# A four-layer hybrid network on one core: the spectral stage reordered, GpSimd's conv preparation moved, two biases as a weight row

**Trace summary.** The page is one execution under the profiler, slowest core; times in us unless marked ns, Lnnn a source line. Parts: engine busy times, 40 slices in busy tenths (PEclk is TensorE's granted clock), DMA queues, the critical chain, the costliest instruction groups (busy, mean ns, idle before and its releaser), DMA issues.

```text
span 507.7 us, 10002 instructions
## 1 busy us (share of the span) xinstructions
PE 437.9 (86%) x3990; PEld 324.8 (64%) x3990; DVE 282.7 (56%) x913; ACT 195.0 (38%) x293; POOL 123.2 (24%) x164
## 2 busy tenths in 40 slices
PE   5747697898776799889999998899998979999997
PEld 4646455565563567555666666566665657999996
DVE  8951564696673435432364739767465682543522
ACT  1602153332022243413535633554533346645541
POOL 6911296440113022100000102001005241240500
PEclk9878888899897989958999999999988998999999
DMA  8500450000000000000000000000000000000000
GB/s 205 103 1 5 68 113 1 1 1 0 1 0 1 1 0 1 1 1 1 1 1 1 3 0 4 1 0 3 2 1 1 1 1 1 1 17 4 13 17 17
DMA packets 13646, 7.59 MB, mean 15 GB/s; under 512 B 11130, under 2 KB 13242, under 8 KB 13498
## 3 DMA queue, kind: packets, MB, share of 16 engines
q1 hardware_dynamic: 13602, 6.96, 6.1%
HBM read 6.17 MB, written 0.79 MB: 14 GB/s over the span
## 4 chain that ended last, share of the span: by engine, by line
PE 65%; DVE 20%; POOL 5%; issue 5%; ACT 4%; DVEq 0%; POOLq 0%
PE psum L1083 8%; PE psum L1074 7%; PE psum L939 5%; PE psum L856 4%; PE psum L914 3%; PE psum L976 3%; PE psum L714 3%; DVE arena L1532 3%; PE psum L745 3%; PE psum L875 3%; DVE stats L1262 3%; PE psum L794 2%; PE psum L963 2%; DVE normed L1281 2%; PE psum L844 2%
## 5 line engine op out<-in xcount | busy, mean ns | idle before, releaser
L1677 POOL TENSOR_SCALAR moments<-moments 128x4 f32<-128x4 f32 (+1 forms) x35 | 8.0, 229 | 273.8 <-DVE moments L1266 273.8
L1532 DVE TENSOR_REDUCE arena<-psum 128x2 f32<-128x256 f32 x96 | 48.8, 550 | 29.4 <-PE psum L943 29.4
L1214 ACT ACTIVATE arena<-psum 128x1536 f32<-128x1536 f32 x24 | 34.8, 1451 | 65.0 <-PE psum L981 65.0
L939 PE MATMUL psum<-arena 32*128 32x256 f32 (+1 forms) x384 | 46.3, 360 | 6.1 <-DVE arena L1532 5.7
L1083 PEld LDWEIGHTS psum<-e_w,hidden 128*128 128x128 f32 x384 | 45.1, 192 | 1.2
L1083 PE MATMUL psum<-e_w,hidden 128*128 128x96 f32 x384 | 44.9, 274 | 0.0
L1251 ACT ACTIVATE hidden<-psum,e_b 128x512 f32<-128x512 f32 x48 | 32.3, 687 | 31.5 <-PE psum L1074 31.3
L1281 DVE TENSOR_SCALAR normed<-X,moments,rstd 128x96 f32<-128x96 f32 x90 | 30.3, 440 | 21.1 <-POOL rstd L1680 21.1
L1659 DVE SCALAR_TENSOR_TENSOR X<-psum,gates,X 128x96 f32<-128x96 f32 x64 | 15.9, 311 | 43.9 <-PE psum L1083 43.9
L1680 POOL TENSOR_TENSOR rstd<-moments,exponent 128x4 f32<-128x4 f32 (+1 forms) x35 | 36.5, 1042 | 2.9
L939 PEld LDWEIGHTS psum<-arena 32*128 32x128 f32 x384 | 26.1, 191 | 15.0 <-DVE arena L1532 9.4
(11 more groups left out here) (207 smaller groups left out, 919.6 us busy)
## 6 DMA issues: line engine op xcount, KB each, us to landing
arena<-in_spec_w SPq DMA_DIRECT2D x2, 702.0 KB
e_w<-in_L_ffn_w SPq DMA_DIRECT2D x8, 144.0 KB, 3.8
X<-in_x SPq DMA_DIRECT2D x4, 192.0 KB, 3.4
out_x<-X SPq DMA_DIRECT2D x4, 192.0 KB, 1.9
const_b<-in_const_b SPq DMA_DIRECT2D x1, 592.0 KB, 13.5
const_a<-in_const_a SPq DMA_DIRECT2D x1, 354.5 KB, 3.0
mlp_w<-in_L_conv_mlp_w SPq DMA_DIRECT2D x2, 144.0 KB, 10.4
qw<-in_L_ffn_W SPq DMA_DIRECT2D x2, 144.0 KB, 5.3
```

The lines of the kernel that those rows point to most:

```text
L939: nc.tensor.matmul(banks[e][:, q0:q0 + n], q_t[rows, j % 2, col0 + q0:col0 + q0 + P], k_t[rows, j % 2, col0:col0 + n], start=not q0, stop= ...
L1214: nc.scalar.activation(probs_t[:, i % 2], psum[:, 2:2 + STRIPS, 0:384], ACT.Exp).then_inc(group_drained["t"], 1)
L1532: ins = nc.vector.tensor_reduce(nmax[:, i % 2, t, 64 * h + HD:64 * h + HD + 33:32], psum[:, 0:2, cols], AX.X, ALU.max, negate=True)
```

**Starting point.**

| | before |
|---|---|
| median time | 510.76 us (509.5 to 512.02, 2 runs) |
| the profiled execution | 509.54 us, span 507.7 us |
| TensorE matmul / VectorE / ScalarE / GpSimd busy | 437.9 / 282.7 / 195.0 / 123.2 us |
| mean granted TensorE clock | 0.936 of full |

**Task.**

```python
# L0: spectral mixing, then an MLP
xn = layernorm(x)
xf = rfft2(xn, axes=(1, 2)).reshape(B, 16, 9, 8, 12)          # 8 blocks of 12 channels
o1 = einsum('bhwni,hwnio->bhwno', xf, w1) + b1                # complex, a matrix per frequency
xs = irfft2(relu(o1.real) + 1j * relu(o1.imag))
x  = x + xs + gelu(layernorm(xs) @ mlp_w1 + mlp_b1) @ mlp_w2 + mlp_b2
# L1: depthwise 3x3 convolution on 192 channels, exponential averages in four directions, MLP
local = conv3x3_depthwise(layernorm(x) @ w_in + b_in, k_conv)
mixed = 0.25 * (lr + rl + tb + bt of local) + local
x = x + (layernorm(mixed) @ w_out + b_out)
x = x + gelu(layernorm(x) @ w1 + b1) @ w2 + b2
# L2: causal attention without a projection bias, binarised feed-forward
# L3: causal attention with b_proj, then 4 experts of which the best 2 are mixed
```

**Modification.**

- ScalarE, and not VectorE, clears the padding rows of the first weight block, and clears the two conv padding buffers there and then (before: GpSimd, late). The buffers and the tap matrices move to a part of the arena that the spectral stage does not use; the transposed spectrum moves to `hidden`.
- The gains are computed after the second chunk of the first norm, ahead of the third; the constants they read are loaded after the second input chunk.
- Four transform banks each for VectorE and ScalarE (before: five and three), and 20 idle matmuls before the spectral ones (before: 12).
- GpSimd negates the second weight block after the first norm has been applied to all chunks, clears most padding rows after the folding, and builds the tap matrices before the norm of xs. The taps arrive in one load, laid out by the host.
- An inverse bank holds half the images of one token half (before: half the output channels of one token half), so two banks are enough for the norm of two chunks.
- VectorE adds xs to X, chunk by chunk, in the update (before: GpSimd).
- The biases of L1's w_out and L3's projection become row 96 of weights padded to 128 rows, against a row of ones; their GpSimd additions are gone.

```diff
@@ -449,21 +450,21 @@
         spec_w = [ar([POS, BINS]) for _ in range(2)]
         spec_x = ar([2, POS, GB, B])
         spec_o = ar([BS, POS, 2], 2 * 32)
-        spec_ot = ar([KT, BS, 2 * 32], KROWS)
+        spec_end = ar.at
+        spec_ot = hidden[:, :, :, :].rearrange("p a k n -> p (a k n)")[:, 0:KT * BS * 2 * 32].rearrange(
...
         mixed = ar([TILES, INNER])
...
         probs_t = ar([2, STRIPS, 384])
         o_raw = ar([2, QT_W])
...
+        ar.at = max(ar.at, spec_end)
+        tap_diag = ar([2, PE_TAPS, P])
+        pad = [ar([LEAD + B * IMG + 1]), ar([LEAD + B // 2 * IMG + 1])]
         qy1, qh = hidden[:, 0], hidden[:, 1]
         qmax, qmax1, qrec, qdiag = (sb("qmax", [P, 2, QG]), sb("qmax1", [IMGS, len(GAMMA_SEQ)]),
...
-        SPEC_DVE, SPEC_ACT = (1, 3, 4, 6, 7), (0, 2, 5)
-        BIASED = (L0B, L1A, L1B, A3)
+        SPEC_DVE, SPEC_ACT = (1, 3, 5, 7), (0, 2, 4, 6)
+        BIASED = (L0B, L1B)
...
         def inv_out(h, j):
-            return xs.rearrange("p (b h) (n o) -> p h o n b", h=HALVES, o=BS)[:, h, OH * j:OH * j + OH]
-
-        L0_DMAS, L1_DMAS, L2_DMAS, Q_DMAS, L3_DMAS = 6, 18, 5, 4, 12
+            return xs.rearrange("p (b h) (n o) -> p h o n b", h=HALVES, o=BS)[:, h, :, :, IB * j:IB * j + IB]
+
+        def inv_bank(ps):
+            return ps[:, 0:IB * C].rearrange("p (o n b) -> p o n b", o=BS, b=IB)
+
+        L0_DMAS, L1_DMAS, L2_DMAS, Q_DMAS, L3_DMAS = 6, 14, 3, 4, 12
         col = lambda v: v.rearrange("(p o) -> p o", o=1)
...
@@ -803,12 +807,13 @@
             pe.wait_ge(const_b_loaded, 16)
             inverse = [pe_bank(pe, "inv", n) for n in range(2 * HALVES)]
             for k in range(KT):
-                for h in range(HALVES):
-                    for j in range(2):
-                        landed(pe, "spec_t", k, j)
-                        ps, filled = inverse[2 * h + j]
-                        mm = nc.tensor.matmul(ps[:, 0:64 * OH], idft[0:KROWS, k, tok(h)],
-                                              spec_ot[:, k, OH * j:OH * j + OH, :].rearrange("p o m -> p (o m)"),
+                for j in range(2):
+                    landed(pe, "spec_t", k, j)
+                for j in range(2):
+                    for h in range(HALVES):
+                        ps, filled = inverse[2 * j + h]
+                        mm = nc.tensor.matmul(inv_bank(ps), idft[0:KROWS, k, tok(h)],
+                                              spec_ot[:, k].rearrange("p o (n b) -> p o n b", b=B)[:, :, :, IB * j:IB * j + IB],
                                               start=(k == 0), stop=(k == KT - 1))
                         if k == KT - 1:
...
@@ -1100,7 +1107,10 @@
 
 
             act.wait_ge(idle_ready, 1)
-            nc.scalar.activation(idle_act[:, :], idle_w[:, 0:1], ACT.Identity)
+            nc.scalar.activation(spec_w[0][32:64], idle_w[32:64, 0:1].unsqueeze(2).broadcast_to([32, POS, BINS]), ACT.Copy
+                                 ).then_inc(spec_w_zero[0], 1)
+            for v in pad:
+                nc.scalar.activation(v, idle_w[:, 0:1].broadcast_to([P, v.shape[-1]]), ACT.Copy).then_inc(pad_zero, 1)
             act.wait_ge(const_a_loaded, 16)
...
-            for h in range(HALVES):
-                ps, drained = read_bank(act, "inv", 2 * h)
-                nc.scalar.activation(inv_out(h, 0), ps[:, 0:64 * OH].rearrange("p (o n b) -> p o n b", o=OH, b=B),
-                                     ACT.Copy).then_inc(drained, 1)
+            for j in range(2):
+                ps, drained = read_bank(act, "inv", 2 * j)
+                nc.scalar.activation(inv_out(0, j), inv_bank(ps), ACT.Copy).then_inc(drained, 1)
...
                     dve.wait_ge(bias_added, bias_no(l, c))
                 v = X[:, CT * c:CT * c + CT, :]
+                if l == L0B:
+                    nc.vector.tensor_tensor(v, v, xs[:, CT * c:CT * c + CT, :], ALU.add).then_inc(x_plus_xs, 1)
+                    dve.wait_ge(x_plus_xs, c + 1)
                 nc.vector.tensor_tensor(v, ps[:, 0:C * CT].rearrange("p (t c) -> p t c", c=C), v,
                                         ALU.add).then_inc(drained, 1)
...
             nc.vector.memset(idle_w[:, :], 0.0).then_inc(idle_ready, 1)
-            nc.vector.memset(spec_w[0][32:64], 0.0).then_inc(spec_w_zero[0], 1)
             for c in range(CHUNKS):
                 dve.wait_ge(x_loaded[c], 16)
                 moments_of(L0A, c, x_tile(c))
                 if c:
                     scaled(L0A, c - 1, x_tile(c - 1))
-            dve.wait_ge(const_a_loaded, 16)
-            dve.wait_ge(n1_loaded, 16)
-            every = [P, 2, GB]
-            nc.vector.tensor_tensor(block_gain[:, :, :], nmask.unsqueeze(1).broadcast_to(every),
-                                    n1[:, 0].unsqueeze(2).broadcast_to(every), ALU.mult).then_inc(gain_ready, 1)
-            nc.vector.scalar_tensor_tensor(block_dc[:, :, :], nmask.unsqueeze(1).broadcast_to(every), float(TOK) ** 0.5,
-                                           n1[:, 1].unsqueeze(2).broadcast_to(every), ALU.mult, ALU.mult
-                                           ).then_inc(gain_ready, 1)
+                if c == 1:
+                    dve.wait_ge(const_a_loaded, 16)
+                    dve.wait_ge(n1_loaded, 16)
+                    every = [P, 2, GB]
+                    nc.vector.tensor_tensor(block_gain[:, :, :], nmask.unsqueeze(1).broadcast_to(every),
+                                            n1[:, 0].unsqueeze(2).broadcast_to(every), ALU.mult).then_inc(gain_ready, 1)
+                    nc.vector.scalar_tensor_tensor(block_dc[:, :, :], nmask.unsqueeze(1).broadcast_to(every), float(TOK) ** 0.5,
+                                                   n1[:, 1].unsqueeze(2).broadcast_to(every), ALU.mult, ALU.mult
+                                                   ).then_inc(gain_ready, 1)
             scaled(L0A, c, x_tile(c))
             dve.wait_ge(gain_ready, 2)
...
-                ps, drained = read_bank(dve, "inv", 2 * h + 1)
-                nc.vector.tensor_copy(inv_out(h, 1),
-                                      ps[:, 0:64 * OH].rearrange("p (o n b) -> p o n b", o=OH, b=B)
-                                      ).then_inc(drained, 1)
-            for k in range(2 * HALVES):
-                landed(dve, "inv", k)
-            norms(L0B, range(CHUNKS), lambda c: lambda t: xs[:, CT * c + t, :])
+            for j in range(2):
+                ps, drained = read_bank(dve, "inv", 2 * j + 1)
+                nc.vector.tensor_copy(inv_out(1, j), inv_bank(ps)).then_inc(drained, 1)
+                chunks = range(CHUNKS // 2 * j, CHUNKS // 2 * (j + 1))
+                if j:
+                    for c in range(chunks[0]):
+                        scaled(L0B, c, xs_tile(c))
+                for k in range(2):
+                    landed(dve, "inv", 2 * j + k)
+                for c in chunks:
+                    moments_of(L0B, c, xs_tile(c))
+            for c in chunks:
+                scaled(L0B, c, xs_tile(c))
 
             ps, drained = read_bank(dve, "signprep", 0)
...
+                        wait_normed(pool, *last)
                         value_columns()
                         head_columns()
                 bias_after(*last)
@@ -1727,7 +1738,7 @@
...
+            wait_normed(pool, L0A, CHUNKS - 1)
             pool.wait_ge(block_w_loaded[1], 16)
             dst, src = spec_w_copy(1, 0)
...
-            for v in PADDED:
+            for v in normed_t:
                 nc.gpsimd.memset(v[C:P], 0.0).then_inc(pad_rows, 1)
-            pool.wait_ge(pad_rows, len(PADDED))
+            pool.wait_ge(pad_rows, len(normed_t))
             for n in range((2 * NF - 1) // PPB + 1):
                 landed(pool, "spec", n)
...
             nc.gpsimd.tensor_copy(kept[:, :, :, 0, 1], folded[:, :, :, 0, 0]).then_inc(spec_folded, 1)
             pool.wait_ge(spec_folded, 3)
+            for v in PADDED[len(normed_t):]:
+                nc.gpsimd.memset(v[C:P], 0.0).then_inc(pad_rows, 1)
+            pool.wait_ge(pad_rows, len(PADDED))
             pool.wait_ge(const_b_loaded, 16)
             nc.gpsimd.tensor_copy(ident_b[:, :], ident).then_inc(bf_ready, 1)
             nc.gpsimd.tensor_copy(mask_b[:, :], cb("mask")).then_inc(bf_ready, 1)
-            rstds(L0B)
-            for k in range(2 * HALVES):
-                landed(pool, "inv", k)
             pool.wait_ge(l0_loaded, 16 * L0_DMAS)
             for c in range(CHUNKS):
-                x = X[:, CT * c:CT * c + CT, :]
-                nc.gpsimd.tensor_tensor(x, x, xs[:, CT * c:CT * c + CT, :], ALU.add).then_inc(x_plus_xs, 1)
-                pool.wait_ge(x_plus_xs, c + 1)
                 add_bias(L0B, c)
-
-            for v in pad:
-                nc.gpsimd.memset(v, 0.0).then_inc(pad_zero, 1)
-
-            pool.wait_ge(l1_loaded, 16 * L1_DMAS)
+            for n in range(SBANKS):
+                landed(pool, "spec", n)
+            pool.wait_ge(kcol_loaded, 16)
             for k in range(2):
                 for n in range(PE_TAPS):
```

(70 more changed lines are left out.)

7 lines of the change are left out of this document (1 added, 6 removed).

**Effect.**

| | before | changed |
|---|---|---|
| median time | 512.6 us (10 runs, 503.0 to 515.7) | 490.1 us (11 runs, 482.9 to 495.7) |
| the profiled execution | 509.5 us, span 507.7 | 482.9 us, span 480.9 |

The account below looks back on a forecast made before the run. The first 100 us were taken as bound by a chain through VectorE, GpSimd and TensorE, not transfers. 8.0 + 2.8 + 1.2 + 3.05 - 0.6 + 0.5 = 15 us gave 496 us, range 490 to 502.

Parts of the forecast that it names:

- First stage: Before the spectral matmuls (start 32.66 us): freed normalisation 6.0 us plus one bank fewer for VectorE 2.0 us, together 8.0 us.
- the freed normalisation: Last input chunk: with GpSimd's negation waiting, VectorE's normalisation should end near 14.1 instead of 20.10 us, 6.0 us sooner.
- the fourth bank that ScalarE takes over: First stage: VectorE empties four banks, not five, at two operations of 1.0 us each, 2.0 us; ScalarE can absorb it.
- Inverse: Banks hold half the images, so moments of two chunks overlap the last matmuls; first normalised chunk some 2.8 us sooner.
- Clock in the first MLP: TensorE idles less before its first MLP matmuls, where six take 4.43 us and later ones 2.84: perhaps 1.2 us.
- Wait at the conv's entry: TensorE, done at 82.01 us, transposes at 85.06 because GpSimd's tap matrices hold back a normalisation: 3.05 us return.
- VectorE's added additions: Conv entry: they cost about 0.6 us in the chain before the third chunk.
- The eight additions of biases: GpSimd's eight fewer additions of 1 us may give 0.5 us; the two bias rows cost no matmul.
- The feared way to a slower kernel: TensorE at half clock through spectral stages and first MLP adds 11 + 22 us, 529 us; slower by over 2%: 0.02.

**Why the prediction was right, and where its sum was too small.**

**The cause.** The spans of the two traces differ by 26.8 us, in two nearly equal parts. TensorE is idle for 13.7 us less (56.1 instead of 69.8), and it is busy for 13.1 us less (424.8 instead of 437.9) with the same work and eight idle matmuls more, at a mean granted clock of 0.967 instead of 0.936.

Most of the idle time went because GpSimd's work was moved away from VectorE's norms. In the kernel before, GpSimd negated a weight block while VectorE normalised the last input chunk, and four operations that need 1.05 us took 6.98; later its queue held a power of the conv's first norm back until the pads were cleared and the tap matrices built. With that one negation moved behind the norm and nothing else changed, the kernel before starts its spectral stage 5.8 us sooner (26.84 instead of 32.66) and takes 507.3 instead of 511.0 us. With the additions, pads and tap matrices put back behind the norm of xs, TensorE waits 4.19 us at the conv's entry, and the changed kernel starts its conv at 87.2 instead of 78.9 us; 1.7 us of this is an inverse that ran at a lower clock before any of that work.

By the Trainium skill, SBUF — State Buffer, section "Who interferes with whom", VectorE in a two-port mode and GpSimd exclude each other for a whole instruction, and whichever was first keeps the ports. The traces agree that one waits for the whole instruction of the other: in the kernel before VectorE's last three operations are over only behind the negation and the copy that follows it, at 20.10 us, and with the negation early in the changed kernel the normalisation ends at 17.75 us and the negation at 17.68. On which is first they agree once (the held operation starts at 12.54 us, the negation at 12.45) and do not decide it in the kernel before (13.12 and 13.17).

**First stage, forecast 8.0 us, measured 9.0.** The forecast took 6.0 from the freed normalisation and 2.0 from the fourth bank that ScalarE takes over. Moving the negation alone gave 5.8; with five banks given back to VectorE the changed kernel's spectral stage starts 1.98 us later. What the forecast left out is that the last normalisation also begins 1.3 us sooner (11.81 instead of 13.12), as VectorE no longer starts with a clear of 2.94 us: its first moments begin at 3.18 instead of 4.72 us. This was not undone by itself. It also left out a small price: six of VectorE's copies take 6.63 us beside GpSimd's negation and copy, and 6.12 in the kernel before, where GpSimd clears rows beside them.

**Inverse, forecast 2.8 us for the overlap: mis-sized.** From the last matmul of the inverse to the first transposition of the MLP it is 4.74 us in the kernel before and 3.54 in the changed kernel, so the overlap gives 1.2 us; with the old inverse in the changed kernel it is 4.73 again. That this transposition came 2.9 us later in that test, as forecast, is luck: 1.7 us of it is an inverse that started later and ran at a lower clock, which the test does not change. Between the two kernels the inverse itself fell from 6.91 to 5.43 us in the same way.

**Clock in the first MLP, forecast 1.2 us, mis-sized.** From the first transposition to the conv TensorE is busy for 28.9 us before and 25.8 after, 3.1 us less for the same work: the granted clock is 0.90 and 1.00. The first six matmuls fell from 4.43 to 2.81 us. That the shorter wait ahead of them is the reason, as the forecast had it, is not shown: with five banks for VectorE they took 4.51 us behind the same wait of 2.23 us. At the conv's entry the matmuls behind the wait were slower too: with that wait put back, six of them take 4.16 us instead of 2.74.

**Wait at the conv's entry, forecast 3.05 us, right.** The transposition now follows the down matmuls at once, and with the preparation put back TensorE waits 4.19 us. The 0.6 us for VectorE's added additions were right as well: one takes 0.56 us, in the chain, ahead of the third chunk.

**The eight additions of biases, forecast 0.5 us, too small, but its true size is open.** Put back, they stretch a normalisation from 1.05 to 1.71 us, and TensorE is idle for 0.45 us more ahead of the conv and 0.6 us more in L2 and L3: about 1 us of waits. That kernel takes 496.9 us, a ratio to the kernel before of 0.970 (0.963 to 0.978) where the changed kernel has 0.960 (0.946 to 0.974); the intervals overlap. L2 and L3 last 302.4 us in its trace and 300.4 in the kernel before, and 295.5 to 298.7 in the five without these additions. Nearly all of the 6.7 us to the changed kernel is busy time of TensorE, at a granted clock of 0.95 instead of 0.97. In the 50 us that start 170 us after the first matmul of L2, the clock is 0.93 in both kernels with the additions and 0.97 to 1.00 in the five without. That they cost clock there is likely, but with one trace each, and a scatter of 3.2 us among the five, it is not shown.

**The sum.** 15 us were forecast and the medians differ by 22.5; 490.1 us lies inside the forecast's lower bound of 490 by 0.1 us, and with executions from 482.9 to 495.7 us that is luck. The step that failed is to count the clock in one stretch only, at 1.2 us: the traces have 13.1 us of it. The stretches from the conv on are 7.9 us shorter, where the forecast had at most the 0.5 us of the biases. The conv from its first matmul to L2 takes 109.5 us before, and 105.8 to 107.4 in the six traces of the changed kernel and its variants, though TensorE's idle time there is not shorter (18.1 and 19.0 us): the gain is busy time, 91.5 against 87.3 us, at a clock of 0.92 against 0.97. It is not GpSimd's additions of biases, since with them put back the stretch is 105.9 us. The weights widened from 96 to 128 rows were never taken back, and which earlier or inner gap decides it was not isolated, so the cause of the higher clock is open. The feared way to a slower kernel, a clock that stays at half, did the opposite: the mean granted clock rose from 0.936 to 0.967 in the traces, and lies between 0.934 and 0.967 in all executions of the changed kernel, against 0.913 to 0.941 in those of the kernel before that were timed beside the variants.

**What to carry to other kernels.**

Look at what GpSimd does while VectorE runs short operations from SBUF to SBUF in the chain: if one of VectorE's groups takes several times its usual mean, move GpSimd's instruction and not VectorE's. In an in-order queue, put preparation that needs no late input ahead of the small steps that others wait for. When gaps of TensorE go away, look at the clock of every later stretch too, and judge single parts by the times of events in the traces where totals scatter by 2.6%. The start of a stage carries the clock's scatter too; the time between two events that matmuls do not fill carries little of it. Here, from the last matmul of the inverse to the first transposition, it is 4.74 us in the kernel before, 4.73 in the changed kernel with the old inverse, and 3.53 or 3.54 in the five traces with the new one.

**What the runs showed of the hardware.**

The blocking goes both ways: GpSimd can hold VectorE up, and VectorE GpSimd. GpSimd's clear of 128x128 elements takes 0.20 us in the kernel before; in the changed kernel it overlaps VectorE's copy of a weight block in SBUF and takes 1.00:

```profile
19.44 1.27 DVE L1355 COPY arena<-arena 48x1728 f32<-48x1728 f32 x1
19.85 1.00 POOL L1748 MEMSET ones<- 128x128 f32 x1
```

Equal gaps do not give equal clocks. Ahead of the first MLP matmuls TensorE idles 2.23 us in the changed kernel and in the one with five and three banks, behind the same twelve idle matmuls; six matmuls then take 2.81 us in one and 4.51 in the other, which had started 2 us later. The Trainium skill, TensorE: Matmul & The Clock Gate, section "What's actually happening", says that the activity monitor behind the clock runs freely and does not restart with the kernel, so that the moment of a change depends on where the work falls. These two traces agree. A shift of 2 us cost 1.7 us more in those six matmuls.

Even without a shift the clock differs. In the changed kernel and in the one with the conv preparation put back, the inverse starts at 40.73 and 40.72 us; its sixteen matmuls take 5.43 us in one and 7.12 in the other. A gain of a few microseconds behind such a point can be the clock's and not the change's.
